# A graph network's first dense stage: smaller groups, shared normalization steps, additions on TensorE

## What was changed

The stage works on 512 nodes, four per partition, in 98 groups, with all steps unrolled. GpSimd no longer adds the biases: TensorE adds x by a matmul with the identity into PSUM, and the bias by a matmul with three bf16 rows that sum to it; VectorE and ScalarE read the sums from PSUM. The statistics of the three normalizations, of groups n, n-3 and n-4, go into one buffer, and one combination, one root, one reciprocal and one shift serve all three. TensorE works one step after or ahead of the engines that make its inputs and use its results. VectorE combines the halves of `bn_stats` itself in place of `bn_aggr`. Records are made 1,250 at a time, once in nine steps from step 5, their arithmetic in three parts in three steps, with two sets of buffers; GpSimd does only their gathers and scatters. x has 6 buffers in place of 3, the row that is stored 7 in place of 3.

```diff
-            wide = lambda b, q: b[0:q, :].unsqueeze(1).to_broadcast((q, GT, D))
-            gp.wait_ge(s.s_b12, 1)
-            def body(n, u, stage):
-                if g := stage(1):
-                    c, w, q, at = g
-                    if again_step(c):
-                        gp.wait_ge(s.s_x3, c - DSLOTS + 1)
-                        hold(gp, s)
-                    nc.gpsimd.tensor_tensor(xb[w][0:q], x[w][0:q], wide(b12, q), ALU.add).then_inc(s.s_xb, 1)
-                if g := stage(0):
-                    c, w, q, at = g
-                    gp.wait_ge(s.ld[w], uses(K, c, w) * 16 + 16)
-                    if again_step(n):
-                        gp.wait_ge(s.s_h1, c - DSLOTS + 1)
-                    hold(gp, s)
-                    nc.gpsimd.tensor_tensor(xa[w][0:q], x[w][0:q], wide(K.b2row, q), ALU.add).then_inc(s.s_xa, 1)
...
+LT = 4
+KR = 10
+XSLOTS, RSLOTS = 6, 7
+SCALED = (0, 3, 4)
+REC_FIRST, REC_EVERY = 5, 9
...
+def record_step(n, part):
+    r, at = divmod(n - REC_FIRST, REC_EVERY)
+    return r if at == part and n >= REC_FIRST else None
...
+def first_bufs(s):
+    F = Box()
+    F.x = [s.sb(f"x{u}", [D, LT, D]) for u in range(XSLOTS)]
+    F.row = [s.sb(f"row{u}", [D, LT, ROW]) for u in range(RSLOTS)]
+    F.h1, F.h2 = s.sb("h1", [D, LT, D]), s.sb("h2", [D, LT, D])
+    F.ht1, F.ht3 = s.sb("ht1", [D, LT, D]), s.sb("ht3", [D, LT, D])
+    F.st = s.sb("st", [D, 3 * LT, 6])
+    F.mean2, F.diff, F.var = (s.sb(n, [D, 3 * LT]) for n in ("mean2", "diff", "var"))
+    F.sd, F.rstd, F.shift = (s.sb(n, [D, 3 * LT]) for n in ("sd", "rstd", "shift"))
+    F.xa = [s.ps(f"xa{u}", [D, LT, D]) for u in range(2)]
+    F.y = [s.ps(f"y{u}", [D, LT, D]) for u in range(2)]
+    F.t1, F.t3 = s.ps("t1", [D, LT, D]), s.ps("t3", [D, LT, D])
+    F.g = s.ps("g", [D, LT, HEADS])
...
+def first_tensor(nc, pe, s, F, K, groups, n):
+    NG = len(groups)
+    if n + 1 < NG:
+        c, (at, q) = n + 1, groups[n + 1]
+        pe.wait_ge(s.ld[c % XSLOTS], 16 * (c // XSLOTS) + 16)
+        if c >= 2:
+            pe.wait_ge(s.s_h1, c - 1)
+        nc.tensor.matmul(F.xa[c % 2][0:q], K.ident[0:q, 0:q], F.x[c % XSLOTS][0:q], start=True, stop=False)
+        nc.tensor.matmul(F.xa[c % 2][0:q], K.onesb[0:3, 0:q], K.b3s[:, HEADS:HEADS + 1, :].to_broadcast((3, LT, D)),
+                         start=False, stop=True).then_inc(s.s_xa, 1)
+    if 0 <= n - 2 < NG:
+        c, (at, q) = n - 2, groups[n - 2]
+        if c >= 2:
+            pe.wait_ge(s.s_x3, c - 1)
+        nc.tensor.matmul(F.y[c % 2][0:q], K.ident[0:q, 0:q], F.x[c % XSLOTS][0:q], start=True, stop=False)
+        pe.wait_ge(s.s_c1, c + 1)
+        for t in range(LT):
+            nc.tensor.matmul(F.y[c % 2][0:q, t, :], F.ht1[:, t, 0:q], K.w1[:], start=False, stop=False)
+        nc.tensor.matmul(F.y[c % 2][0:q], K.onesb[0:3, 0:q], K.b3s[:, HEADS + 1:HEADS + 2, :].to_broadcast((3, LT, D)),
+                         start=False, stop=True).then_inc(s.s_y, 1)
+    if 0 <= n - 1 < NG:
+        c, (at, q) = n - 1, groups[n - 1]
+        pe.wait_ge(s.s_h1, c + 1)
+        if c:
+            pe.wait_ge(s.s_c1, c)
+        for t in range(LT):
+            last = nc.tensor.transpose(F.t1[:, t, 0:q], F.h1[0:q, t, :], K.ident[0:q, 0:q])
+        last.then_inc(s.s_t1, 1)
+    if 0 <= n - 6 < NG:
+        c, (at, q) = n - 6, groups[n - 6]
+        pe.wait_ge(s.s_c3, c + 1)
+        if c:
+            pe.wait_ge(s.s_row, c)
+        for t in range(LT):
+            last = nc.tensor.matmul(F.g[0:q, t, :], F.ht3[:, t, 0:q], K.wd[:], start=True, stop=True)
+        last.then_inc(s.s_g, 1)
+    if 0 <= n - 5 < NG:
+        c, (at, q) = n - 5, groups[n - 5]
+        pe.wait_ge(s.s_h3, c + 1)
+        if c:
+            pe.wait_ge(s.s_c3, c)
+        for t in range(LT):
+            last = nc.tensor.transpose(F.t3[:, t, 0:q], F.row[c % RSLOTS][0:q, t, D:2 * D], K.ident[0:q, 0:q])
+        last.then_inc(s.s_t3, 1)
...
+def first_scaled(n, groups):
+    parts = [k for k, lag in enumerate(SCALED) if 0 <= n - lag < len(groups)]
+    if not parts:
+        return None
+    q = max(groups[n - SCALED[k]][1] for k in parts)
+    return slice(parts[0] * LT, (parts[-1] + 1) * LT), q
...
+def first_scalar(nc, act, s, F, K, groups, n):
+    NG = len(groups)
+    part = first_scaled(n, groups)
+    if part:
+        k, q = part
+        act.wait_ge(s.s_stat, n + 1)
+        nc.scalar.activation(F.sd[0:q, k], F.var[0:q, k], ACT.Sqrt, bias=K.eps[0:q, :], scale=1.0 / D).then_inc(s.s_sd, 1)
+    if 0 <= n - 1 < NG:
+        c, (at, q) = n - 1, groups[n - 1]
+        act.wait_ge(s.s_t1, c + 1)
+        if c:
+            act.wait_ge(s.s_y, c)
+        nc.scalar.copy(F.ht1[:, :, 0:q], F.t1[:, :, 0:q]).then_inc(s.s_c1, 1)
+    if part:
+        act.wait_ge(s.s_sc, n + 1)
+    if n < NG:
+        c, (at, q) = n, groups[n]
+        if c:
+            act.wait_ge(s.s_t1, c)
+        for t in range(LT):
+            nc.scalar.activation(F.h1[0:q, t, :], F.xa[c % 2][0:q, t, :], ACT.Relu, bias=F.shift[0:q, t:t + 1],
+                                 scale=F.rstd[0:q, t:t + 1])
+        nc.scalar.drain().then_inc(s.s_h1, 1)
+    if 0 <= n - 3 < NG:
+        c, (at, q) = n - 3, groups[n - 3]
+        if c:
+            act.wait_ge(s.s_x3, c)
+        for t in range(LT):
+            nc.scalar.activation(F.h2[0:q, t, :], F.y[c % 2][0:q, t, :], ACT.Relu, bias=F.shift[0:q, LT + t:LT + t + 1],
+                                 scale=F.rstd[0:q, LT + t:LT + t + 1])
+        nc.scalar.drain().then_inc(s.s_h2, 1)
+    if 0 <= n - 4 < NG:
+        c, (at, q) = n - 4, groups[n - 4]
+        row = F.row[c % RSLOTS]
+        for t in range(LT):
+            nc.scalar.activation(row[0:q, t, D:2 * D], row[0:q, t, 0:D], ACT.Relu,
+                                 bias=F.shift[0:q, 2 * LT + t:2 * LT + t + 1],
+                                 scale=F.rstd[0:q, 2 * LT + t:2 * LT + t + 1])
+        nc.scalar.drain().then_inc(s.s_h3, 1)
+    if 0 <= n - 5 < NG:
+        c, (at, q) = n - 5, groups[n - 5]
+        act.wait_ge(s.s_t3, c + 1)
+        if c:
+            act.wait_ge(s.s_g, c)
+        nc.scalar.copy(F.ht3[:, :, 0:q], F.t3[:, :, 0:q]).then_inc(s.s_c3, 1)
...
+def first_combine(nc, v, s, F, K, groups, n):
+    NG = len(groups)
+    if part := first_scaled(n, groups):
+        k, q = part
+        st = F.st[0:q, k]
+        nc.vector.tensor_tensor(F.diff[0:q, k], st[:, :, 1], st[:, :, 4], ALU.subtract)
+        nc.vector.tensor_tensor(F.var[0:q, k], st[:, :, 2], st[:, :, 5], ALU.add)
+        nc.vector.tensor_tensor(F.mean2[0:q, k], st[:, :, 1], st[:, :, 4], ALU.add)
+        v.drain()
+        nc.vector.tensor_tensor(F.diff[0:q, k], F.diff[0:q, k], F.diff[0:q, k], ALU.mult)
+        v.drain()
+        nc.vector.scalar_tensor_tensor(out=F.var[0:q, k], in0=F.diff[0:q, k], scalar=D / 4.0, in1=F.var[0:q, k],
+                                       op0=ALU.mult, op1=ALU.add)
+        nc.vector.drain().then_inc(s.s_stat, 1)
+    if 0 <= n - 7 < NG:
+        c, (at, q) = n - 7, groups[n - 7]
+        v.wait_ge(s.s_g, c + 1)
+        nc.vector.tensor_tensor(F.row[c % RSLOTS][0:q, :, 2 * D:ROW], F.g[0:q],
+                                K.bdrow[0:q, :].unsqueeze(1).to_broadcast((q, LT, HEADS)), ALU.add)
+        nc.vector.drain().then_inc(s.s_row, 1)
...
+def first_stats(nc, F, src, q, k):
+    for t in range(LT):
+        nc.vector.bn_stats(F.st[0:q, k * LT + t, :], src[0:q, t, 0:D])
...
+def first_vector(nc, v, s, F, K, groups, n):
+    NG = len(groups)
+    if part := first_scaled(n, groups):
+        k, q = part
+        v.wait_ge(s.s_sd, n + 1)
+        nc.vector.reciprocal(F.rstd[0:q, k], F.sd[0:q, k])
+        v.drain()
+        nc.vector.scalar_tensor_tensor(out=F.shift[0:q, k], in0=F.mean2[0:q, k], scalar=-0.5, in1=F.rstd[0:q, k],
+                                       op0=ALU.mult, op1=ALU.mult)
+        nc.vector.drain().then_inc(s.s_sc, 1)
+    if n + 1 < NG:
+        c, (at, q) = n + 1, groups[n + 1]
+        v.wait_ge(s.s_xa, c + 1)
+        first_stats(nc, F, F.xa[c % 2], q, 0)
+    if 0 <= n - 2 < NG:
+        c, (at, q) = n - 2, groups[n - 2]
+        v.wait_ge(s.s_y, c + 1)
+        first_stats(nc, F, F.y[c % 2], q, 1)
+    if 0 <= n - 3 < NG:
+        c, (at, q) = n - 3, groups[n - 3]
+        row = F.row[c % RSLOTS]
+        v.wait_ge(s.s_h2, c + 1)
+        if c >= RSLOTS:
+            v.wait_ge(s.st[c % RSLOTS], 16 * (c // RSLOTS))
+        nc.vector.scalar_tensor_tensor(out=row[0:q, :, 0:D], in0=F.h2[0:q], scalar=0.25, in1=F.y[c % 2][0:q],
+                                       op0=ALU.mult, op1=ALU.add).then_inc(s.s_x3, 1)
+        v.drain()
+        first_stats(nc, F, row, q, 2)
+    v.drain()
...
+            record_gathers(nc, gp, s, R, K, 0)
+            for r in range(NR):
+                if r + 1 < NR:
+                    record_gathers(nc, gp, s, R, K, r + 1)
+                record_scatters(nc, gp, s, R, K, r)
...
+            v.wait_ge(s.s_xa, 1)
```

(254 more changed lines are left out.)

146 lines of the change are left out of this document (15 added, 131 removed).

## What the kernel has to compute

```python
h = relu(layernorm(x));  x = x + L0(h, edges)     # without edges: x + b2
h = relu(layernorm(x));  x = x + L1(h, edges)     # without edges: x + h @ W1 + b1
h = relu(layernorm(x));  x = x + L2(h, edges)     # without edges: x + h / 4
h = relu(layernorm(x));  x = x + L3(h, edges)     # eight heads h @ W3[k] + b3[k], gated by
                                                  # softmax(h @ W_dict + b_dict)
```

## Baseline

| | before |
|---|---|
| median time (lowest to highest) | 5655.58 us (5652.43 to 5657.64) |
| profiled execution: time, span | 5652.19 us, 5650.5 us |
| busy in the span: PE, DVE, ACT, POOL | 55%, 69%, 42%, 45% |
| mean granted TensorE clock | 0.687 |
| first dense stage: first load of x, last addition to x | 416.6 us, 1578.7 us (79 groups) |

### One profiled run, no edit

The page is one execution under the profiler, slowest core; times in us unless marked ns, Lnnn a source line. Parts: engine busy times, 40 slices in busy tenths (PEclk is TensorE's granted clock), DMA queues, the critical chain, the costliest instruction groups (busy, mean ns, idle before and its releaser), DMA issues. The chain is left out here.

```text
span 5650.5 us, 63720 instructions
## 1 busy us (share of the span) xinstructions
...
## 2 busy tenths in 40 slices
...
PEclk9995555555556877969755565555555569999999
...
DMA packets 657636, 442.91 MB, mean 78 GB/s; under 512 B 280023, under 2 KB 589378, under 8 KB 657086
## 3 DMA queue, kind: packets, MB, share of 16 engines
...
## 5 line engine op out<-in xcount | busy, mean ns | idle before, releaser
L1935 PE MATMUL last_ps_z<-k_w,last_at 128*128 128x512 f32 x1568 | 745.5, 608 | 0.0
L2029 DVE SCALAR_TENSOR_TENSOR last_res<-last_zc,last_gate,last_res 128x128 f32<-128x128 f32 (+1 forms) x1960 | 558.4, 347 | 42.2 <-issue 1.8
L743 POOL DMA_INDIRECT gat_g<-gat_out,gat_rec x200 | 251.5, 1257 | 404.2 <-DMA gat_rec<-records_d 319.0
L1935 PEld LDWEIGHTS last_ps_z<-k_w,last_at 128*128 128x128 f32 x1568 | 274.9, 190 | 319.3 <-issue 319.3
L1848 PE MATMUL first_ps_t<-k_ident,first_row 128*128 128x128 f32 (+1 forms) x395 | 104.3, 429 | 490.6 <-ACTq L1805 490.6
L743 POOL DMA_INDIRECT gat_g<-in_x,gat_rec x200 | 256.0, 1280 | 231.6 <-DMA gat_rec<-records_d 135.6
L1990 ACT ACTIVATE last_zc<-last_ps_z 128x768 f32<-128x768 f32 x392 | 319.9, 816 | 58.0 <-PE last_ps_z L1935 40.9
L1357 POOL DMA_INDIRECT hop_g<-hop,hop_rec x200 | 250.6, 1253 | 90.5 <-issue 58.5
L398 POOL DMA_INDIRECT first_recinf<-node_info,first_recidx x200 | 256.1, 1281 | 68.8 <-issue 68.8
L1482 POOL DMA_INDIRECT gate_g<-hops_sum,gate_rec x200 | 244.2, 1221 | 76.2 <-issue 60.4
L1470 POOL DMA_INDIRECT node_rows<-gate_row,gate_rec x200 | 249.9, 1250 | 60.9 <-issue 60.9
...
...
...
## 6 DMA issues: line engine op xcount, KB each, us to landing
...
```

The costliest lines, as they stand in the source:

```text
L743: nc.gpsimd.indirect_dma_start(g[w][:, k * T + t, :], None, src[:, :], bass.IndirectOffsetOnAxis(ap=rec[w][:].bitcast(I32)[:, t, word:word ...
L1935: return nc.tensor.matmul(ps_z[b][0:q, hs, :], at_[c % 2][:, t, 0:q], K.w3[:, hs, :], start=start, stop=not start)
L2029: nc.vector.scalar_tensor_tensor(out=res[w][0:q, t, :], in0=zc[c % 2][0:q, t, k, :], scalar=gate[c % 3][0:q, t, k:k + 1], in1=before, op0= ...
```

## A guess before measuring

The prediction took a ring through VectorE, 7.2 us per 512 rows, to bound the first dense stage: about 101 steps 730 us, records 50, filling 20, so 800 instead of 1,190; it predicted 5,290 us, range 5,215 to 5,420.

## Timing with the edit

New time over old: 0.9481, so faster.

| | before | after |
|---|---|---|
| median time (lowest to highest) | 5655.90 us (5652.43 to 5657.64) | 5363.86 us (5359.70 to 5369.55) |
| ratio to before, 95% interval | | 0.9481 (0.9470 to 0.9492) |
| profiled execution: time, span | 5652.19, 5650.5 us | 5365.92, 5363.9 us |
| mean granted TensorE clock | 0.687 | 0.739 |
| first dense stage: first load of x to the next stage's first load | 416.6 to 1614.0 us | 417.5 to 1312.8 us |

The kernel is 292 us faster. The stage ends 301.2 us earlier; what follows takes 4,036.5 us before and 4,051.1 us after, so some 15 us are given back in stages that the diff leaves alone.

What follows compares the result with a forecast made beforehand.

Steps and rivals of the forecast that it cites:

- The sum itself: First dense stage: steps 730 us, larger record steps 50, filling 20, so 800 instead of 1,190, or 390 less.
- waits not seen: Allowance, without a size of its own, for waits the prediction did not see, beside part of a lower TensorE clock.
- VectorE no longer stands still behind GpSimd's additions: First dense stage: a 128x5 VectorE scaling lasts 6.62 us, ending as GpSimd's additions of x end; the change removes these.
- Three chains of small instructions become one: First dense stage: shared statistics put at 0.9 us, combining, root and scaling at some 1.8 by estimate, per 512 rows.
- the new step: First dense stage, 512 rows: ReLUs 3.3, x3 addition 0.7, statistics 0.9, combining, root and scaling 1.8, handovers 0.5: 7.2 us.
- the ring that the prediction had described: First dense stage: a cycle through VectorE sets the step at 7.2 us; ScalarE alone needs 6.3, TensorE 6 at full clock.
- The clock: TensorE's granted clock expected to rise from 0.50 as it is kept busy; at the lower level the time is 5,570 us.
- The records: First dense stage: the ten larger steps with work on records add 50 us.
- The other side: Clock stays at 0.50, TensorE's in-order queue adds waits, a 12.8 us step makes about 5,745 us; chance of slower 0.04.
- TensorE's work at that clock: First dense stage, TensorE per 512 rows at clock 0.50: identity additions, biases and old work, about 11 us.

## Review

### Why the prediction was right, and where its sum was off

**Measured.** The kernel went from 5,655.9 to 5,363.9 us, 292 us less; 5,290 had been predicted, with a range of 5,215 to 5,420. The direction and the main cause were right; the gain was 80% of the one forecast. The sum itself, 390 us off the stage, stands for about 5,265 us; that the measured time lies within the range is owed to what had been allowed for waits not seen, more than to the sum.

**The main cause: VectorE no longer stands still behind GpSimd's additions.** The prediction read this from a 128x5 scaling that lasted 6.62 us and ended together with the last of four additions on GpSimd, where others of its shape last 0.17. It gave the standing no price of its own, but built up a new step without it. With only those additions left out of the old kernel (and with them the biases), it took 5,456.0 us: 202 of the 292 us. VectorE's busy time in the stage fell from 956 to 753 us for the same instructions, and the stage from 1,198 to 999 us. The page "SBUF — State Buffer" of the Trainium skill, section "SBUF: two separate sides", says that VectorE and GpSimd share a pair of SBUF ports, held by one of them for a whole instruction, and that VectorE's instructions with two SBUF inputs are among those that contend for it. The trace agrees: the scaling of 6.62 us has two SBUF inputs, while five one-input statistics that overlap an addition take 1.07 us, against 1.06 elsewhere. Two inputs are not the only case, though: a one-input scaling of 128x5 that meets an addition lasts 1.64 us on average, and 0.17 without the additions.

**Three chains of small instructions become one.** The prediction gave this no price of its own. With the three unshared again in the new kernel it took 5,433.4 us, 70 us more. VectorE gets 1.8 us more work in a step, and 0.7 of it shows. That fits two rings side by side: the one through VectorE and ScalarE alone, 6.7 us long (next paragraph), grows by 1.8 to 8.5 us, which a step then takes at a granted clock of 1.00, while steps with TensorE's part at the lower clock stay at 9.6. This part and the first need not add up to the whole, since one was measured in the old kernel and one in the new. What groups of 512 rows, unrolled steps and records in thirds are worth was not measured by itself.

**The term that was mis-sized: the step.** The prediction put the new step at 7.2 us, a ring through VectorE and ScalarE, with TensorE only beside it and fast enough if it needed less than that. Steps without work on records take 8.51 us on average, 1.3 us more, which is 127 us in 97 steps; the records (below) cost 30 us less than forecast. The two make up the 95 us by which the stage, 895 us, exceeds the 800 forecast. What was missed is the order of TensorE's queue. The transposes of h1 (the result of the first ReLU), which ScalarE waits for ahead of its next ReLUs, stand behind the matmuls of y (x + h1 @ W1 in PSUM), and these wait for VectorE's x3 addition, which reads y for the last time; the single buffer of the transposes' copy waits for the same matmuls. So TensorE is a link of the ring. With the transposes moved to the head of its step and a second buffer for the copy, with no work added or removed, the kernel took 5,216.6 us, 147 less, and a step without records 6.7 us: the ring that the prediction had described is there, and somewhat shorter than its 7.2. What the second buffer gave by itself was not measured.

**The clock: risen, but only in part.** The prediction expected TensorE's granted clock to leave 0.50 as its work grew, and allowed for less than all of it. It rose to a mean of 0.76 over the stage. As a link of the ring, TensorE brought its clock into the step: a turn of the ring, one step, takes 7.36 us when TensorE's addition of x into y takes 1.13 us, and 9.63 us when it takes 2.08. The page "TensorE: Matmul & The Clock Gate" of the Trainium skill, section "Part 1: The HAM clock gate", says that the gate is at half or at full rate and at nothing between while fewer than three cores of a die are busy. The trace agrees: the granted clock is 0.50 for 5 us behind 980 us and 1.00 for 9 us behind 986 us, and the mean of 0.76 is made of such stretches. With the order changed the clock was 0.92 for the same instructions, and the step hardly followed it any more: 6.72 to 6.91 us at a clock of 0.81 to 0.85, 6.7 at 1.00. No run parts the order from the clock. As an estimate from the turns without records: 8.51 us as changed, 7.35 at a clock of 1.00 in the same order, 6.76 reordered, so about two thirds of the gain per turn is that the lower clock no longer counts, and one third is the shorter ring.

**The records.** Forecast at 50 us, they cost about 20 in the changed kernel: the three steps of a batch of records take 27.6 us on average where three others take 25.5, ten times. Most of their work vanishes in waits there. In the reordered kernel, with fewer waits, it shows: three such steps take some 7.6, 10.1 and 8.4 us where others take 6.7, 6.0 us together, about 60 in all.

**The other side.** A step of over 12 us at the lower clock was named as the way to a slower kernel. For it, TensorE's work at that clock was put at about 11 us, though its terms, twice 3.2 us and 5.5, add up to 11.9. The slower kernel did not come: the clock rose, and even the slowest steps without records take 9.8 us, one of them with the clock at 0.50 throughout.
